# A two-layer transformer block on one core: a new order of its early steps and of attention's four sets

## The chip, the cores and the metric

The kernel runs on one core of a Trainium2 chip. The metric is the device time of one execution in microseconds. Lower is better.

## The reference

Activations are x, 1024 rows of 256 (two batches of 512). There are six residual additions, each behind a layer norm:

```python
x = x + 0.5 * ghost_ffn(layernorm(x))      # F0: weights are lut[idx], 16 values, 688 wide
x = x + attention(layernorm(x))            # A: sparse attention, 128 heads
x = x + 0.5 * ghost_ffn(layernorm(x))      # F0 again, the same weights
x = x + 0.5 * hadamard_ffn(layernorm(x))   # F1: 1024 wide
x = x + mamba(layernorm(x))                # M: chunked scan
x = x + 0.5 * hadamard_ffn(layernorm(x))   # F1 again
```

The ghost network is `silu(x @ lut[gate].T) * (x @ lut[up].T)`, times `lut[down].T`. Attention keeps for each head only the 32 largest and the 32 smallest keys and their values, and takes a softmax over `q * key` of the one or the other group by the sign of q. The Hadamard network transforms its input and its hidden activations by a Walsh-Hadamard matrix (with random signs) before the products with W_up, W_gate and W_down, and scales the columns.

## The kernel before, in words

The program is one list of steps, `schedule()`. Each engine walks the whole list and issues, in that order, its own part of each step; semaphores alone tie the engines together. So the list fixes the order of work in every engine's queue, and a wait in front of an instruction holds up all that is behind it on that engine. A phase is a pair of network and batch: phases 0 and 1 are F0 of batch 0 and 1, 2 and 3 are attention, 4 and 5 are F0 again, 6 and 7 F1, 8 and 9 M, 10 and 11 F1.

**A phase's frame.** `stats` (VectorE: mean and variance, L1144 to L1149), `rstd` (GpSimd: one power, L793), `xhat` (VectorE: normalised rows, L1160), `front` (TensorE transposes, L1505; ScalarE copies them, L878 or L880; from phase 4 on VectorE also writes the low part, L1169), then for the networks one `unit` per 128 hidden columns (TensorE gate and up, L1560; ScalarE silu, L927; VectorE product, L1306), `tail` (TensorE: the down product, L1649; it can be cut by halves j of the rows and by hidden tiles m) and `resid` (VectorE adds to X, L1203). The unit's PSUM banks are 0 to 3, two at a time, shared with `foldug`.

**Lookups.** `look` j, step 0 to 3 (VectorE, L1115 to L1132) turns a piece of the indices into weights, five pieces in all. A unit of phase 0 or 1 waits until its piece is there (`ghost_w`). In the same list stand the first units and the eight `foldug` steps (TensorE: Hadamard products for W_up and W_gate, L1666, two matrix products each; ScalarE scales and copies, L964).

**Down projection of F1.** GpSimd's `butterfly` (behind the norm of phase 6) adds and subtracts whole tiles of WDN into BUTTER. `folddn` 0 to 3, among the units of phase 6, multiply BUTTER by the 128x128 Hadamard matrix on TensorE (L1675, one matrix product each), scale rows on ScalarE and columns on GpSimd (L800). The matrix product is recorded as two instructions.

**Attention.** There are four sets n (batch n // 2, half of the heads n % 2) of four quads i. For each set:
- `proj`: TensorE projects keys (k), values (v) or queries (q) (L1516), ScalarE copies (L910, L916, L917). Each projection has one of banks 0 to 3. `qt` and `qm` are a second form of the queries and its sign.
- `keys` n, r: VectorE finds eight largest keys a round, four rounds (L1221, L1222, L1224). `turn`: two transposes of the values (L1259). `hots`: one-hot rows of the indices found (L1237 to L1249). `perm`: TensorE, ScalarE and GpSimd (L818) spread the keys.
- `cast` n, 0 and 1: ScalarE rounds the values to bf16 (L1009) and GpSimd subtracts (L728, L730): three bf16 parts. Cast n, 0 waits for the second gather of set n - 1.
- `lay`: ScalarE lays the one-hots out (L998), then SyncE moves them by four DMAs (L638).
- `gather` n, 0 and 1: TensorE, 48 small matrix products each (L1574). `values`: VectorE picks the 32 values (L1270, L1275, L1285).
- for each quad `arg` (TensorE, four score products in banks 0 to 3, L1595; ScalarE four exponentials, L942) and, a quad later, `pv` (TensorE weighted sums, L1607; ScalarE copies, L949). An exponential's buffer has two turns. `ot` (TensorE turns, L1617; ScalarE, L1016), `combine` (VectorE reciprocal, L1296; GpSimd five products, L745 to L749), `oT` (L1701), then the tail and `resid`.

The loop over n and i issues arg, ot, pv of the quad before, and then `steps[(n, i)]`.

**Split of the ghost weights.** For phases 4 and 5 each weight piece is cut into a high and a low part. `gsplit` m, 0 to 6: ScalarE's `high_ghost` rounds piece m into HIGHG and copies piece m - 1 back (L889, L893); VectorE's `low_ghost` subtracts (L1175). They wait for each other by `g_high`, `g_low`, `g_split`. Units of phase 4 wait for `g_split`.

## Time and profile before

| what | us |
|---|---|
| median of three runs | 667.75 |
| lowest and highest | 663.71, 672.28 |
| the profiled execution | 673.95 |
| its span, first to last instruction | 671.8 |
| TensorE busy in it | 593.2 (88%) |
| VectorE busy | 386.0 (57%) |
| ScalarE busy | 214.7 (32%) |
| GpSimd busy | 187.3 (28%) |

The span is what the profile's times count from; 2.15 us of the profiled execution lie around it. That execution is 6.2 us above the median. Its mean granted TensorE clock is 0.919, where 1.00 is 2.4 GHz and 0.50 is 1.2 GHz. PE is TensorE, PEld its weight loads, DVE VectorE, ACT ScalarE, POOL GpSimd, SP SyncE. In a timeline "x8" counts instructions that follow each other, and the bracket behind a line is the engine's idle time before it and what ended it.

### The profile page before, as it was taken

How to read it: one execution, taken by the hardware profiler on the slowest of the kernel's cores; microseconds unless marked ns; L12 is line 12 of the kernel's file. 1: busy time of each engine (PE TensorE's matmuls, PEld its weight loads, DVE VectorE, ACT ScalarE, POOL GpSimd, SP SyncE). 2: the span in 40 equal slices, each digit the busy share in tenths (PEclk: the TensorE clock that was granted, in tenths of full speed). 3: DMA queues.
4: the chain of work that ended last, by engine and by line, in shares of the span. 5: the costliest groups of instructions: out<-in, count | busy, mean ns of one | idle time of the engine just before them, and what ended most of it. 6: DMA issues, size and time to landing. Idle time of an engine off the chain costs nothing.

```text
span 671.8 us, 7049 instructions
## 1 busy us (share of the span) xinstructions
PE 593.2 (88%) x2500; PEld 375.6 (56%) x2500; DVE 386.0 (57%) x703; ACT 214.7 (32%) x373; POOL 187.3 (28%) x177
## 2 busy tenths in 40 slices
PE   0968989987979896999999999996977697999997
PEld 0423346472535553578777876772522453668886
DVE  5899982879197233324453168528589657554221
ACT  0411100646463655621345035700222701112120
POOL 0000003222133320331934019247170446431000
PEclk9979997967878966999999999997787799999999
DMA  8500200000000000000110000000000000000000
GB/s 329 176 0 1 70 0 1 0 17 16 2 8 9 17 1 0 1 1 0 35 48 1 1 0 1 0 1 0 0 0 1 1 1 0 0 1 1 31 1 31
DMA packets 7105, 13.56 MB, mean 20 GB/s; under 512 B 2032, under 2 KB 5152, under 8 KB 6432
## 3 DMA queue, kind: packets, MB, share of 16 engines
q1 hardware_dynamic: 4480, 7.83, 3.6%
q10 hardware_dynamic: 2592, 5.30, 2.1%
q8 instruction: 20, 0.33, 0.2%
q14 instruction: 13, 0.11, 0.1%
HBM read 11.03 MB, written 1.05 MB: 18 GB/s over the span
## 4 chain that ended last, share of the span: by engine, by line
PE 66%; DVE 17%; issue 7%; ACT 6%; DMA 2%; POOL 1%; SPq 1%; DVEq 0%; ACTq 0%; POOLq 0%
PE bank L1560 19%; PE bank L1649 17%; PE bank L1766 8%; PE bank L1516 4%; PE bank L1707 3%; PE bank L1574 3%; DVE U L1120 3%; PE bank L1725 2%; DVE U L1127 2%; PE bank L1505 2%; DVE U L1115 1%; DMA X<-in_x 1%; DVE XH L1160 1%; PE bank L1595 1%; DVE HT L1306 1%
## 5 line engine op out<-in xcount | busy, mean ns | idle before, releaser
L779 POOL TENSOR_TENSOR U<-HT,U 128x512 f32<-128x512 f32 x54 | 58.9, 1109 | 87.4 <-PE bank L1766 51.0
L1766 PE MATMUL bank<-U 128*128 128x512 f32 x96 | 53.8, 671 | 13.8 <-issue 7.2
L793 POOL TENSOR_TENSOR RSTD<-VEPS,NHALF 128x4 f32<-128x4 f32 x12 | 12.6, 1047 | 185.8 <-DVE VEPS L1149 185.7
L1560 PE MATMUL bank<-XTH,WUGH 128*128 128x512 f32 x128 | 57.0, 446 | 0.0
L1649 PE MATMUL bank<-WDN,HT 128*128 128x256 f32 x256 | 56.6, 379 | 0.0
L1560 PE MATMUL bank<-XT,WGHOST 128*128 128x512 f32 (+1 forms) x96 | 44.8, 617 | 10.4 <-DVE WGHOST L1132 8.9
L1310 DVE SCALAR_TENSOR_TENSOR HT<-bank,WSUG,SG 128x512 f32<-128x512 f32 x32 | 23.9, 750 | 51.6 <-PE bank L1560 44.1
L1649 PEld LDWEIGHTS bank<-WDN,HT 128*128 128x128 f32 x256 | 48.5, 190 | 8.0 <-issue 1.4
L1649 PE MATMUL bank<-WGHOST,HT 128*128 128x256 f32 (+1 forms) x192 | 50.0, 416 | 3.2 <-DVE WGHOST L1132 2.0
L1378 DVE TENSOR_TENSOR bank<-bank,U 128x512 f32<-128x512 f32 x54 | 37.5, 698 | 26.1 <-PE bank L1766 21.3
L1560 PE MATMUL bank<-XTL,WUGH 128*128 128x512 f32 x128 | 50.4, 394 | 0.0
L1560 PE MATMUL bank<-XTH,WUGL 128*128 128x512 f32 x128 | 50.3, 393 | 0.0
L1649 PEld LDWEIGHTS bank<-WGHOST,HT 128*128 128x128 f32 (+1 forms) x192 | 38.0, 205 | 15.5 <-issue 7.8
L931 ACT ACTIVATE SG<-bank,WSUG 128x512 f32<-128x512 f32 x32 | 22.0, 686 | 71.2 <-PE bank L1560 66.8
L1595 PE MATMUL bank<-U 32*128 32x512 f32 x128 | 32.8, 772 | 10.4 <-ACT HT L942 5.3
L1766 PEld LDWEIGHTS bank<-U 128*128 128x128 f32 x96 | 18.4, 207 | 39.6 <-issue 29.5
L1516 PE MATMUL bank<-XT,U 128*128 128x512 f32 x64 | 37.2, 726 | 3.2 <-ACT HT L942 2.1
L1203 DVE SCALAR_TENSOR_TENSOR X<-bank,X 128x512 f32<-128x512 f32 x20 | 13.8, 688 | 43.3 <-PE bank L1649 43.2
L1560 PEld LDWEIGHTS bank<-XT,WGHOST 128*128 128x128 f32 (+1 forms) x96 | 17.4, 187 | 36.7 <-issue 22.6
L927 ACT ACTIVATE SG<-bank 128x512 f32<-128x512 f32 (+1 forms) x24 | 14.3, 597 | 65.2 <-PE bank L1560 61.6
L1505 PE MATMUL bank<-CST,XH 128*128 128x128 f32 x96 | 16.2, 324 | 19.6 <-DVE XH L1160 19.6
L1574 PEld LDWEIGHTS bank<-U 128*128 128x128 bf16 x384 | 27.8, 162 | 8.7 <-issue 4.9
(209 smaller groups left out, 1114.6 us busy)
## 6 DMA issues: line engine op xcount, KB each, us to landing
U<-in_w_ug ACTq DMA_DIRECT2D x2, 1024.0 KB, 10.9
U<-in_w_in SPq DMA_DIRECT2D x1, 1344.0 KB, 5.5
U<-in_gu_idx SPq DMA_DIRECT2D x1, 1120.0 KB, 13.8
X<-in_x SPq DMA_DIRECT2D x2, 512.0 KB, 13.6
WDN<-in_w_dn ACTq DMA_DIRECT2D x2, 512.0 KB, 14.1
U<-in_w_qkv SPq DMA_DIRECT2D x1, 1024.0 KB, 4.9
U<-HT SPq DMA_DIRECT2D x16, 64.0 KB, 2.0
CST<-in_cst ACTq DMA_DIRECT2D x1, 892.0 KB, 12.0
```

Of the source, the lines that this page charges most:

```text
L779: nc.gpsimd.tensor_tensor(W[n % WBUFS].rearrange("p (h c) -> p h c", c=HP), xd, ft.unsqueeze(2).to_broadcast([P, NH, HP]), ALU.mult).then_ ...
L931: ins = nc.scalar.activation(SG[u % 2][:, :], src[:, :], ACT.Silu, scale=WSUG16[:, M1 + m:M1 + m + 1])
L1120: ins = nc.vector.tensor_scalar(sel[k].bitcast(i32), mask[0], LUTX[:, k:k + 1].bitcast(i32), LUTB[:, 2 * k:2 * k + 1].bitcast(i32), ALU.bi ...
L1310: ins = nc.vector.scalar_tensor_tensor(HT[b][:, m, :], src[:, :], WSUG16[:, m:m + 1], SG[u % 2][:, :], ALU.mult, ALU.mult)
L1378: nc.vector.tensor_tensor(heads(src[:, :]), heads(src[:, :]), spread(FQ, lv - 1, t), ALU.mult).then_inc(freed, 1)
L1505: ins = nc.tensor.transpose(dst[:, t * P:(t + 1) * P], XH[:, t, k * P:(k + 1) * P], IDENT)
L1516: ins = nc.tensor.matmul(dst[:, :], WQKV[:, k, at * P:(at + 1) * P], XT[b][:, k, :], start=(k == 0), stop=(k == KD - 1))
L1560: ins = nc.tensor.matmul(dst[0:rows, :], w, xt, start=(t == 0), stop=(t == len(terms) - 1))
L1574: ins = nc.tensor.matmul(dst[:, g * 32:(g + 1) * 32], ohb[:, gg], v3[k][:, :, :, gg], start=(k == 0), stop=(k == 2))
L1595: done(nc.tensor.matmul(dst[:, :], AW[n % 2][heads, i * P:(i + 1) * P], QS[b][s][heads, :], start=True, stop=True), "arg", n, i, quad)
L1649: ins = nc.tensor.matmul(dst[:, i * D:(i + 1) * D], lhs(2 * j + i), rhs, start=(m == 0 and i == 0), stop=(m == last and i == 1), skip_grou ...
L1766: done(nc.tensor.matmul(dst[:, :], GM4[:, t, lv, :], W[n % WBUFS] if lv else XDT[b][:, t, :], start=(t == 0 and lv == LEVELS - 1), stop=Tr ...
```

## The change

Four parts. The statistics of phase 0 move behind the third step of lookup 0, and its norm and front behind the fourth; the statistics of phase 1 move behind lookup 1's first step, its norm behind the second; folds are spread anew. The Hadamard products `folddn` stand in lookup 1 and work on WDN as loaded, ScalarE only copies their result, and the butterfly comes after them; the scaling by signs is a step of its own, at the old place, and reads BUTTER. Attention's steps have a new order, and tail (1, 0) of tiles 0 to 3 is moved up into the last lookup. The ghost weights' split is three VectorE instructions per piece, six pieces; ScalarE has no part in it.

```diff
-    out = look(0, [], norm(0) + folds(0, 1)) + [("stats", 1), ("xhat", 1)] + units(0, 0, 1) + [("front", 1)]
-    out += look(1, units(1, 0, 1) + folds(2), folds(3), folds(4), folds(5))
+    out = look(0, [], [], [("stats", 0)], [("xhat", 0), ("front", 0)] + folds(0))
+    out += look(1, [("stats", 1)], [("xhat", 1)] + units(0, 0, 1) + [("front", 1)] + folds(1, 2), units(1, 0, 1) + folds(3),
+                folds(4, 5) + [("folddn", i) for i in range(4)])
     out += look(2, units(0, 1, 2), units(1, 1, 2) + folds(6), units(0, 2, 3) + folds(7), units(1, 2, 3))
     out += look(3, units(0, 3, 4), units(1, 3, 4), units(0, 4, 5), units(1, 4, 5))
-    out += look(4, units(0, 5), [], units(1, 5), tail(0, m1=4))
-
-    out += tail(0, m0=4) + [("resid", 0)] + tail(1, m1=4) + [("stats", 2), ("xhat", 2), ("front", 2)]
-    out += proj(0, "k0") + tail(1, m0=4) + [("clear",)] + keys(0, 0, 1, 2, 3) + proj(0, "v00", "v01") + [("turn", 0)]
-    out += proj(0, "k1", "q0") + [("perm", 0), ("cast", 0, 0), ("hots", 0)] + proj(0, "v10", "v11") + [("lay", 0)]
-    out += [("resid", 1), ("stats", 3), ("cast", 0, 1), ("xhat", 3)] + proj(0, "q1") + [("qt", 0), ("qm", 0)]
+    out += look(4, units(0, 5), [], units(1, 5), tail(0, m1=4) + tail(1, 0, 0, 4))
+
+    out += tail(0, m0=4) + [("resid", 0), ("stats", 2)] + tail(1, 1, 0, 4) + tail(1, m0=4) + [("xhat", 2), ("front", 2)]
+    out += [("resid", 1), ("stats", 3)] + proj(0, "k0") + [("xhat", 3), ("clear",)] + keys(0, 0, 1, 2, 3) + [("front", 3)]
+    out += proj(0, "v00", "v01") + [("turn", 0)] + proj(0, "k1", "q0") + [("perm", 0), ("cast", 0, 0), ("hots", 0)]
+    out += proj(0, "v10", "v11") + [("lay", 0), ("cast", 0, 1)] + proj(0, "q1") + [("qt", 0)] + proj(1, "k0")
+    out += keys(1, 0, 1) + [("qm", 0)] + keys(1, 2, 3)
 
     steps = {
-        (0, 0): [("gather", 0, 0), ("front", 3), ("gather", 0, 1)] + keys(1, 0, 1) + [("values", 0)] + proj(1, "k0"),
-        (0, 1): keys(1, 2, 3) + [("turn", 1), ("cast", 1, 0), ("hots", 1), ("perm", 1)] + proj(1, "v00") + [("lay", 1)],
-        (0, 2): [("cast", 1, 1)] + proj(1, "v01") + keys(2, 0, 1),
-        (0, 3): [("gather", 1, 0)] + proj(1, "k1") + keys(2, 2, 3),
-        (1, 0): [("gather", 1, 1)] + proj(1, "v10") + [("values", 1), ("turn", 2), ("cast", 2, 0), ("hots", 2)],
-        (1, 1): [("cast", 2, 1), ("lay", 2), ("perm", 2)] + proj(1, "v11") + keys(3, 0, 1) + [("combine", 0)] + keys(3, 2, 3),
-        (1, 2): [("gather", 2, 0)] + proj(1, "q0") + [("turn", 3), ("hots", 3)],
-        (1, 3): [("gather", 2, 1)] + proj(1, "q1") + [("qt", 1), ("values", 2), ("qm", 1), ("lay", 3), ("cast", 3, 0)],
-        (2, 0): [("cast", 3, 1)],
-        (2, 1): [("combine", 1), ("perm", 3), ("gather", 3, 0)],
-        (2, 2): [("gather", 3, 1), ("gsplit", 0), ("gsplit", 1)],
-        (2, 3): [("values", 3), ("oT", 0)] + end(2) + [("stats", 4), ("xhat", 4), ("gsplit", 2), ("gsplit", 3)],
+        (0, 0): [("gather", 0, 0), ("gather", 0, 1), ("turn", 1), ("cast", 1, 0), ("hots", 1), ("lay", 1)] + proj(1, "v00", "v01")
+                + [("cast", 1, 1), ("values", 0)],
+        (0, 1): [("perm", 1)] + proj(1, "k1") + keys(2, 0, 1),
+        (0, 2): [("gather", 1, 0)] + keys(2, 2, 3) + [("turn", 2), ("hots", 2)],
+        (0, 3): [("gather", 1, 1), ("cast", 2, 0), ("lay", 2)] + proj(1, "v10") + [("values", 1), ("cast", 2, 1)],
+        (1, 0): proj(1, "v11") + [("perm", 2)] + keys(3, 0, 1),
+        (1, 1): proj(1, "q0") + keys(3, 2, 3) + [("combine", 0), ("turn", 3), ("hots", 3)],
+        (1, 2): [("gather", 2, 0)],
+        (1, 3): [("gather", 2, 1), ("lay", 3), ("cast", 3, 0)] + proj(1, "q1") + [("qt", 1), ("values", 2), ("qm", 1), ("cast", 3, 1)],
+        (2, 0): [("gather", 3, 0), ("gather", 3, 1), ("values", 3), ("perm", 3)],
+        (2, 1): [("combine", 1), ("gsplit", 0), ("gsplit", 1)],
+        (2, 2): [("gsplit", 2), ("gsplit", 3)],
+        (2, 3): [("oT", 0)] + end(2) + [("stats", 4), ("xhat", 4)],
         (3, 0): [("gsplit", 4), ("gsplit", 5)],
-        (3, 1): [("front", 4), ("combine", 2), ("gsplit", 6)],
+        (3, 1): [("front", 4), ("combine", 2)],
     }
...
-        out += [("folddn", m - 2)] if 2 <= m < 6 else []
+        out += [("signs", m - 2)] if 2 <= m < 6 else []
...
             def butterfly():
 
-                pool.wait_ge(wdn_in, 32)
+                copied(pool, "folddn", 2)
+                copied(pool, "folddn", 3)
...
-                elif kind == "folddn":
+                elif kind == "signs":
 
                     i = at[0]
-                    copied(pool, "folddn", i)
+                    pool.wait_ge(signs_ready, i + 1)
...
                 elif kind == "folddn":
 
                     i = at[0]
+                    src = full(act, "folddn", i)
+                    nc.scalar.activation(WDN[:, 2 * i:2 * i + 2, :].rearrange("p m n -> p (m n)"), src[:, :],
+                                         ACT.Copy).then_inc(emptied("folddn", i), 1)
+                elif kind == "signs":
+
+                    i = at[0]
                     if i == 0:
                         act.wait_ge(small_in, 16 * 10)
-                    src = full(act, "folddn", i)
-                    link(nc.scalar.activation(WDN[:, 2 * i, :], src[:, 0:D], ACT.Copy, scale=SUDP[:, 2 * i:2 * i + 1]))
...
+                        act.wait_ge(butter, 2)
+                    both = BUTTER[i // 2][:, (i % 2) * 2 * D:(i % 2 + 1) * 2 * D]
+                    link(nc.scalar.activation(WDN[:, 2 * i, :], both[:, 0:D], ACT.Copy, scale=SUDP[:, 2 * i:2 * i + 1]))
...
-            def low_ghost(m):
+            def split_ghost(m):
+
                 at = ghost_tile(m)
-                dve.wait_ge(g_high, m + 1)
-                nc.vector.tensor_tensor(WGUL[:, at], WGU[:, at], HIGHG[m % 2][:, 0:at.stop - at.start],
-                                        ALU.subtract).then_inc(g_low, 1)
+                high = HIGHG[m % 2][:, 0:at.stop - at.start]
+                link(nc.vector.tensor_copy(high.bitcast(f32r), WGU[:, at]))
+                link(nc.vector.tensor_tensor(WGUL[:, at], WGU[:, at], high, ALU.subtract))
+                nc.vector.tensor_copy(WGUH[:, at], high.bitcast(f32r)).then_inc(g_split, 1)
...
                     if i == 0:
-                        pe.wait_ge(butter, 2)
+                        pe.wait_ge(wdn_in, 32)
                     dst = begin("folddn", i)
-                    done(nc.tensor.matmul(dst[:, :], HAD, BUTTER[i // 2][:, (i % 2) * 2 * D:(i % 2 + 1) * 2 * D],
+                    done(nc.tensor.matmul(dst[:, :], HAD, WDN[:, 2 * i:2 * i + 2, :].rearrange("p m n -> p (m n)"),
                                           start=True, stop=True), "folddn", i)
```

## Rows read from the trace of the kernel before

**Rows 1.** Windows by stretch: start:end, length, busy of each engine, granted clock, DMA.
```profile
98.00:120.00 22.00, 20.70 (x67) 14.69 (x68) 5.19 (x17) 2.54 (x5) 6.38 (x12) 0.77 0.00 1
140.00:157.00 17.00, 15.03 (x120) 10.39 (x124) 14.34 (x38) 3.09 (x7) 0.56 (x1) 0.53 0.01 1
157.00:258.00 101.00, 86.75 (x578) 45.84 (x570) 56.47 (x132) 54.20 (x95) 28.64 (x20) 0.85 0.04 9
258.00:278.00 20.00, 17.56 (x81) 8.96 (x82) 4.65 (x6) 15.50 (x32) 3.71 (x4) 0.68 0.00 0
278.00:450.00 172.00, 170.30 (x744) 129.69 (x745) 78.22 (x147) 61.73 (x106) 64.25 (x62) 1.00 0.03 9
```

**Rows 2.** Timeline of VectorE, lookups: start, length, engine, line, tiles, idle before.
```profile
10.87 1.41 DVE L1144 BATCH_NORM_STATS2 STAT<-X 128x6 f32<-128x256 f32 x4 [1.45 <-DMA X<-in_x]
...
26.60 0.69 DVE L1306 TENSOR_TENSOR HT<-bank,SG 128x512 f32<-128x512 f32 x1 [1.31 <-PE bank L1560]
...
51.33 0.68 DVE L1306 TENSOR_TENSOR HT<-bank,SG 128x512 f32<-128x512 f32 x1
```

**Rows 3.** Timeline of TensorE, lookups: units, folds.
```profile
28.15 3.67 PE L1560 MATMUL bank<-XT,WGHOST 128*128 128x512 f32 x8 [0.79 <-ACT XT L880]
...
31.66 7.12 PE L1666 MATMUL bank<-U,CST 128*128 128x512 f32 x16
...
45.12 8.99 PE L1560 MATMUL bank<-XT,WGHOST 128*128 128x512 f32 x16 [6.33 <-DVE WGHOST L1132]
```

**Rows 4.** Timeline of TensorE, tails of phases 0 and 1 and front 2.
```profile
89.05 7.17 PE L1649 MATMUL bank<-WGHOST,HT 128*128 128x256 f32 x32
...
98.26 16.33 PE L1649 MATMUL bank<-WGHOST,HT 128*128 128x256 f32 x48 [2.04 <-DVE WGHOST L1132]
...
114.43 1.04 PE L1505 MATMUL bank<-CST,XH 128*128 128x128 f32 x8
```

**Rows 5.** Timeline of VectorE, attention: first key search, values 1, turn 2, split.
```profile
119.74 0.69 DVE L1221 MAX8 U<-U 128x8 f32<-128x512 f32 x1 [9.68 <-ACT U L917]
...
184.91 0.76 DVE L1270 TENSOR_TENSOR HT<-bank,U 128x256 f32<-128x256 f32 x2 [9.19 <-PE bank L1574]
...
188.57 1.30 DVE L1259 STREAM_TRANSPOSE HT<-U 128x512 f32<-128x512 f32 x2
...
257.28 1.28 DVE L1175 TENSOR_TENSOR LOWS<-WGHOST,U 128x512 fp32r<-128x512 f32 x2
```

**Rows 6.** Timeline of ScalarE, attention: layout 0, split, exponentials.
```profile
134.49 1.98 ACT L998 ACTIVATE HT<-HT 128x1024 bf16<-128x1024 bf16 x1
...
258.00 0.63 ACT L893 ACTIVATE WGUH<-U 128x512 fp32r<-128x512 f32 x1 [8.11 <-DVE LOWS L1175]
258.53 2.04 ACT L942 ACTIVATE HT<-bank 128x512 f32<-128x512 f32 x4
```

**Rows 7.** Timeline of TensorE, attention to the first unit of phase 4.
```profile
140.66 3.63 PE L1574 MATMUL bank<-U 128*128 128x32 bf16 x48 [1.37 <-DMA U<-HT]
...
149.22 3.75 PE L1516 MATMUL bank<-XT,U 128*128 128x512 f32 x4
...
158.40 1.96 PE L1516 MATMUL bank<-XT,U 128*128 128x512 f32 x4
...
259.17 3.53 PE L1595 MATMUL bank<-U 32*128 32x512 f32 x8 [5.11 <-ACT HT L942]
...
277.88 0.50 PE L1560 MATMUL bank<-XTH,WGUH 128*128 128x512 f32 x1
```

**Rows 8.** Three lines of the source: nanoseconds min/median/max, first and last start.
```profile
L1246 DVE TENSOR_TENSOR HT<-U,CST x4: 1218/1644/3153, 130.7 to 208.9; 128x1024 bf16<-128x1024 f32 x4
...
L728 POOL TENSOR_TENSOR HT<-HT,U x4: 2120/2632/3107, 131.6 to 223.4; 128x1024 f32<-128x1024 f32 x4
...
L1675 PE MATMUL bank<-U,CST x8: 590/592/595, 351.6 to 363.8; 128*128 128x512 f32 x8
```

**Rows 9.** Group of combine's second product, 136 to 278 us: busy us, mean ns, idle.
```profile
L746 POOL TENSOR_TENSOR U<-U 128x512 f32<-128x512 f32 x3 | 3.9, 1289 | 0.2
```

More of the change, by code:

```diff
@@ L46, in schedule @@
 def schedule():
-    def norm(p):
-        return [("stats", p), ("xhat", p), ("front", p)]
     def units(p, m0=0, m1=None):
@@ L538, in program @@
         butter = sem("butter")
+        signs_ready = sem("signs_ready")
         fold_scaled = sem("fold_scaled")
@@ L546, in program @@
         w_split = sem("w_split")
-        g_high = sem("g_high")
-        g_low = sem("g_low")
         g_split = sem("g_split")
@@ L880, in take_xT @@
                         nc.scalar.activation(XT[b][:, k, :], src[:, :], ACT.Copy).then_inc(emptied("xT", p, k), 1)
-            def high_ghost(m):
-                if m == 0:
-                    act.wait_ge(v_turned, B * SETS)
-                if m < M0:
-                    at = ghost_tile(m)
-                    if m >= 2:
-                        act.wait_ge(g_split, m - 1)
-                    nc.scalar.activation(HIGHG[m % 2][:, 0:at.stop - at.start].bitcast(f32r), WGU[:, at], ACT.Copy).then_inc(g_high, 1)
-                if m:
-                    at = ghost_tile(m - 1)
-                    act.wait_ge(g_low, m)
-                    nc.scalar.activation(WGUH[:, at], HIGHG[(m - 1) % 2][:, 0:at.stop - at.start].bitcast(f32r), ACT.Copy).then_inc(g_split, 1)
             def high_weights(m):
@@ L968, in _ @@
                     i = at[0]
+                    src = full(act, "folddn", i)
[3 more added lines that the diff above has]
+                    i = at[0]
                     if i == 0:
                         act.wait_ge(small_in, 16 * 10)
-                    src = full(act, "folddn", i)
-                    link(nc.scalar.activation(WDN[:, 2 * i, :], src[:, 0:D], ACT.Copy, scale=SUDP[:, 2 * i:2 * i + 1]))
-                    nc.scalar.activation(WDN[:, 2 * i + 1, :], src[:, D:2 * D], ACT.Copy,
-                                         scale=SUDP[:, 2 * i + 1:2 * i + 2]).then_inc(emptied("folddn", i), 1)
+                        act.wait_ge(butter, 2)
+                    both = BUTTER[i // 2][:, (i % 2) * 2 * D:(i % 2 + 1) * 2 * D]
+                    link(nc.scalar.activation(WDN[:, 2 * i, :], both[:, 0:D], ACT.Copy, scale=SUDP[:, 2 * i:2 * i + 1]))
+                    nc.scalar.activation(WDN[:, 2 * i + 1, :], both[:, D:2 * D], ACT.Copy,
+                                         scale=SUDP[:, 2 * i + 1:2 * i + 2]).then_inc(signs_ready, 1)
                 elif kind == "clear":
@@ L977, in _ @@
                     nc.scalar.activation(NEGA[:, :], NEGA[:, :], ACT.Exp).then_inc(nega_ready, 1)
-                elif kind == "gsplit":
-                    high_ghost(*at)
                 elif kind == "wsplit":
@@ L1415, in _ @@
                 elif kind == "gsplit":
-                    if at[0] < M0:
-                        low_ghost(*at)
+                    split_ghost(*at)
                 elif kind == "wsplit":
```

## The prediction

> **What bounds the kernel now.** I read the busy time by stretch first. From 98 to 278 us (attention and what leads into it) TensorE's granted clock averages between 0.53 and 0.85 of full speed over most of the time and the engine also has gaps, while from 278 to 450 us it is busy throughout at clock 1.00 [rows 1]. So before 278 us an order can win time, and between 278 and 450 us only work taken off TensorE counts. The engines' timelines tell the rest. VectorE sets the end of the lookups: from 27 us on it has no gap. Before that it waits five times: 1.45 us for X, for the reciprocal root, for the second X, for the root again, and 1.31 us for a unit, some 5.7 us in all (the first and the last stand in [rows 2]). In attention no single engine is full. TensorE, ScalarE and VectorE hand work to each other in written order, and whoever stands first in a queue with an unmet wait stops what is behind it. Two such places are seen: TensorE idles 5.11 us before 259.17, waiting for ScalarE's exponentials, and ScalarE sits 8.11 us before 258.00 in the weight split, waiting for VectorE [rows 6, 7], whose subtraction stands behind the residual, the statistics and the norm of phase 4.
>
> **1. The first norms in the lookups.** Removed: the five waits, 5.7 us. Walk of the new order: lookup 0's third step runs while X lands (12.0), statistics to 14.1, fourth step to 16.2, norm 0 to 17.6, lookup 1's first two steps with statistics between them to 28.1, norm 1 to 29.4, unit (0,0) at once to 30.0, third step to 35.1. But VectorE next wants unit (1,0), and TensorE has now, behind norm 1: front 1 (1.1), folds 1 and 2 (4 folds took 7.12 us, so 3.5), a wait of 0.8 for bank 2 to be copied, then the unit, 3.6 [rows 3]. That is ready at 38.4: a new stall of 3.4 us. Lookup 1 ends at 42.9 where it ended at 45.1. Then TensorE has folds 3, 4, 5 (5.2 us) and the four Hadamard products of the down projection, which take half a fold each (one product for two), 3.4 us in all. It reaches unit (0,1) at 47.7 and ends it at 51.3. In the old order VectorE took this unit at 51.33 with no wait [rows 2]. So the lookups gain nothing by this walk: 0. Best case -2.2 (the unit is not late). Worst case: TensorE's gap ahead of norm 1 (unit (0,0) ends near 26.5, so 2.9 us) halves its clock. Units (0,1) and (1,1) took 8.99 us for twice the work of a 3.67 us unit, after a gap of 6.33 us [rows 3], and after a gap of only 2.04 the tails ran slow too [rows 4]. Then front and folds 1 and 2 cost twice, and the stall at 51.3 grows by 4 to 7 us. I take 0 and keep -2 and +7.
>
> **2. Down projection's Hadamard products.** What I paid for above is removed late: eight matmuls between 351 and 364 us [rows 8], which is half of a fold each, 8 x 0.43 = 3.4 us [rows 3, 8], inside a stretch where TensorE is nearly always busy at full clock [rows 1]. -3.4, all of it on the path. ScalarE's and GpSimd's scalings stay where they were and read SBUF instead of PSUM. GpSimd's butterfly now waits for ScalarE's copies, which are done 280 us earlier. Bounds: -3 to -3.6.
>
> **3. Phase 1's early tail.** TensorE ran out of tails at 96.22, waited 2.04 us for the last lookup, and then did 48 tail matmuls in 16.33 us, mostly at half clock; front 2 came at 114.43 [rows 4]. Now tail (1,0) fills the gap: 96.2 + 3.6 = 99.8, then 8 + 8 matmuls of phase 0 to 103.4, (1,1) to 107.0, and the last 16 to 110.6, where norm 2 (ready at 108.7) no longer matters. The 16 matmuls are half of the 32 that took 7.17 [rows 4]. Front 2 at 110.6 is 3.8 us earlier. Between front 2 and the first key search lay 119.74 - 114.43 = 5.3 us [rows 4, 5]. VectorE uses just this time for residual 1, statistics 3 and norm 3. Keys start at 115.9: -3.8. If the clock falls all the same: 0.
>
> **4. Attention's new order.** VectorE's part of a set (keys, turn, one-hots) is 134.49 - 119.74 = 14.75 up to ScalarE's layout, which takes 1.98; the gather starts 4.2 us after its end [rows 5 to 7]. A gather is 3.6 us at either clock, a projection 1.96 at full and 3.75 at half, values 3.65 after the second gather (184.91 to 188.57), a step's exponentials 2.04 [rows 5 to 7]. With keys at 115.9, gather (0,0) starts at 136.3 (before 140.66). VectorE is through with keys 1, turn 1 and one-hots 1 at 144.5 and with values 0 at 148.8. In the old order the second set's one-hots came only after values 0, and set 2's after values 1, at 190. This is the main gain: each set's search lies a quad or two earlier, so that gathers no longer wait for one-hots. If all ran at full clock, I get gather (1,1) ending at 165.3 (was 184.9), gather (3,1) at 206, phase 2's tail at 223.9, and unit (4,0) at 239.5, where it now starts at 277.88 [rows 7]. The wait at 254 to 259 is gone in it.
>
> The clock won't stay full. It was low for (1 - 0.53) x 2 x 17 + (1 - 0.85) x 2 x 101 + (1 - 0.68) x 2 x 20 = 59 of 138 us, 43% [rows 1]; behind the gathers from 140.66 on, the projection at 149.22 shows the price [rows 7]. TensorE's work other than gathers from 143 us on is about 59 us at full clock (seven projections 12, queries 2, arguments 16, weighted sums 16, turns 6, the rest 7). Low for 43% of it: +25, of which some 10 fall into waits for ScalarE that the full-clock walk holds. 239.5 + 15 = 255. A second walk, with half clock only for the 3.5 us behind each gather and 7 behind a pair, gives 251. I take 255: unit (4,0) 23 us earlier, 3.8 of it from part 3. Bounds: 239.5 (-38) and 268 (-10).
>
> **5. The split on VectorE alone.** Added to VectorE: two copies for each of six pieces, 128x512 mostly. No row shows this copy. Its nearest rows are ScalarE's own and the subtraction, 0.69 us for 128x512 (1.28 for two beside 257.28) [rows 5]; the low end is half of it. A piece costs 1.4 to 2.1 us, the first four 6 to 8.5 us. They lie behind combine 1 and ahead of residual 2, where VectorE waits for GpSimd's products, the output turn and the tail, some 12 us. Nothing is added to the path; ScalarE loses its 8.11 us stall. Without that cover the cost would be up to 8.5.
>
> One rule speaks against it. One-hots took 3.15 us instead of 1.22 and GpSimd's subtraction 3.11 instead of 2.12 when the two ran together [rows 8]. The new copies run beside GpSimd's combine 1, which is on the path to the output turn: at the ratio of these rows its five products, some 5.6 us by the 1.29 of its second [rows 9], would become 8.2. The Trainium skill (GPSIMD Engine Reference, Specifications) says that the two engines share SBUF interfaces and that VectorE's two-port modes contend, and VectorE: DVE Perf Modes (The perf-mode tier table) gives fp32 copies in SBUF such a mode, at twice the rate. By it the sum would be 2.6 us worse (644 instead of 641); without it nothing. I leave it in the range.
>
> **Sum.** 0 - 3.4 - 23 = -26.4 (part 3 is inside the 23). The profiled execution took 673.95 us (span 671.8); it would take 647.5. It stands 6.2 us above the median of 667.75, and I subtract from the median: 641.
>
> **The rivals.** (A) The forecast, 634 to 648. (B) The clock takes most of it: the back-to-back gathers of sets 0 and 3 keep the clock low, as it was from 140 to 157 (0.53 [rows 1]), and each projection's 3.75 holds up the arguments that share its bank. Attention gains 10 in place of 23: 654. For it: each gather was followed by a fall; against: now dense projections follow the first pair. (C) The lookups' stall: the clock falls in the gap before norm 1, +7: 648, and with a slightly worse attention 651. (D) Slower: the low clock lasts through attention. With all 59 us of TensorE's other work at half speed, unit (4,0) comes at 239.5 + 59 - 10 = 288, 10 later than now: 667.75 + 10 - 3.4 = 674. It decides against the change from the point where the low share passes some 80% of that work (38 + 3.4 + 10 of 59 us); it was 43%, and only 140 to 157 reached it. (E) The order doesn't do what it says: ScalarE's in-order cast of the next set waits for the gathers of this one, so sets stay in lockstep and only parts 2 and 3 count: -7, 661. Against it: the cast waits only 4 us in the walk, with exponentials already done. (F) The clock stays high nearly throughout: 626.
>
> **Numbers.** A 0.56, B 0.17, C 0.12, D 0.03, E 0.06, F 0.06. Range 629 to 657: it leaves out D, E and most of F. What this measurement can tell from no change is about 2%, the line at 654.4. Faster by more: A, C, F and half of B, 0.82; within: 0.15; slower: 0.03.
>
> **What would show it.** VectorE stalls ahead of unit (1,0) (some 3 us) and the lookups end near 98 us as before; no gap and clock 1.00 in the tails, keys at 116; gather (1,1) ending between 165 and 170; no ScalarE wait on the split; unit (4,0) near 255 with a low clock behind gathers; 278 to 450's stretch shorter by 3.4. Wrong if the lookups end past 102, or if unit (4,0) starts later than 265.

## The result, and the profile after

The changed kernel takes 648.31 us (median of four runs, 647.75 to 649.25). The kernel before took 666.33 us beside it (four runs, 663.71 to 672.28). The ratio is 0.9714, with a 95% interval of 0.967 to 0.9758: 2.9% faster, 18.0 us. The forecast was 641 with a range of 629 to 657. The time lies in the range, 7.3 us above the point. The profiled execution of the changed kernel took 647.75 us, with a span of 645.9. The profiled execution of before (673.95), like two of the last seven timed runs of before further down, counts as a slow one, more than 1.5% above the fastest of its kernel, so the second profile of before (663.08) stands beside it below.

The windows of the kernel after, with stretches that answer to those of [rows 1] (columns as there):

```profile
98.00:120.00 22.00, 17.32 (x73) 11.99 (x71) 12.33 (x28) 3.81 (x6) 5.73 (x4) 0.98 0.01 1
118.00:126.00 8.00, 4.17 (x11) 2.77 (x12) 7.90 (x14) 2.26 (x4) 4.09 (x11) 0.57 0.00 0
140.00:157.00 17.00, 15.36 (x120) 9.87 (x120) 15.92 (x39) 9.37 (x14) 3.93 (x2) 0.80 0.13 31
157.00:240.00 83.00, 76.16 (x548) 43.45 (x545) 55.74 (x110) 46.70 (x83) 25.42 (x18) 0.85 0.03 8
240.00:259.50 19.50, 18.33 (x108) 8.91 (x106) 9.92 (x24) 12.63 (x26) 4.41 (x5) 0.95 0.01 1
```

From 98 to 120 the clock is 0.98 where it was 0.77, and from 140 to 157 it is 0.80 where it was 0.53 (1.00 and 0.68 in the second profile of before). VectorE is busy for 15.92 of these 17 us where it was busy for 14.34: searches now stand where waits stood. A second row, 118 to 126, had no counterpart in the forecast: half of TensorE's time is idle there and its clock is at 0.57.

TensorE's timeline after has the milestones that the forecast named:

```profile
34.57 3.67 PE L1553 MATMUL bank<-XT,WGHOST 128*128 128x512 f32 x8 [0.87 <-ACT WUG L951]
...
89.98 22.36 PE L1642 MATMUL bank<-WGHOST,HT 128*128 128x256 f32 x96
112.27 1.09 PE L1498 MATMUL bank<-CST,XH 128*128 128x128 f32 x8
114.30 1.95 PE L1509 MATMUL bank<-XT,U 128*128 128x512 f32 x4 [0.94 <-ACT XT L880]
121.83 1.97 PE L1498 MATMUL bank<-CST,XH 128*128 128x128 f32 x8 [5.58 <-DVE XH L1152]
...
170.69 3.58 PE L1567 MATMUL bank<-U 128*128 128x32 bf16 x48
...
259.53 0.50 PE L1553 MATMUL bank<-XTH,WGUH 128*128 128x512 f32 x1
```

The 96 tail matmuls run without a gap from 89.98 on (the row at 98.26 of [rows 4] had waited 2.04), and front 2 starts at 112.27, not at 114.43. But then TensorE idles for 5.58 us before front 3, for VectorE's norm 3. Gather (1,1) ends at 170.69 + 3.58 = 174.3 (forecast: 165 to 170), and unit (4,0) starts at 259.53 (forecast: near 255; before: 277.88 [rows 7]).

VectorE's timeline after, from the lookups and the way into attention:

```profile
38.38 0.69 DVE L1300 TENSOR_TENSOR HT<-bank,SG 128x512 f32<-128x512 f32 x1 [3.74 <-PE bank L1553]
...
51.62 0.69 DVE L1300 TENSOR_TENSOR HT<-bank,SG 128x512 f32<-128x512 f32 x1 [2.41 <-PE bank L1553]
...
116.31 4.50 DVE L1152 TENSOR_SCALAR XH<-X,MV,RSTD 128x256 f32<-128x256 f32 x1 [1.12 <-POOL RSTD L793]
...
121.70 0.68 DVE L1215 MAX8 U<-U 128x8 f32<-128x512 f32 x1
```

The first stall of the lookups, 3.74 us at 38.38, is the one that was walked (3.4 at 38.4). The first key search starts at 121.70. Forecast was 115.9, before it was 119.74 [rows 5]. The third row says why: the first instruction of norm 3 takes 4.50 us, where all four of norm 2 take 1.38, before and after. GpSimd's timeline of the same kernel and moment:

```profile
115.27 1.01 POOL L793 TENSOR_TENSOR RSTD<-VEPS,NHALF 128x4 f32<-128x4 f32 x1 [6.68 <-DVE VEPS L1141]
116.23 3.51 POOL L714 MEMSET U<- 128x4096 bf16 x1
119.68 0.99 POOL L716 MEMSET U<- 128x512 f32 x2
120.72 1.80 POOL L721 MEMSET U<- 32x16 f32 x8
```

The step `clear` stands behind reciprocal root 3 in GpSimd's queue, and its condition (norm 2 is there) has long been met. So the memsets start at 116.23, 0.08 us ahead of the norm. The norm's first instruction ends at 116.31 + 4.50 = 120.81, 0.14 us after the large memsets (119.68 + 0.99 = 120.67).

The trace of before already had a small case of this. Its norm 3 stood behind the first searches, where no key search waited for it, and ran beside a subtraction of GpSimd. VectorE's timeline of the kernel before, then GpSimd's:

```profile
138.51 3.18 DVE L1160 TENSOR_SCALAR XH<-X,MV,RSTD 128x256 f32<-128x256 f32 x4 [1.12 <-POOL RSTD L793]
```

```profile
138.44 2.12 POOL L730 TENSOR_TENSOR U<-HT,U 128x1024 bf16<-128x1024 f32 x1
```

The four instructions took 3.18 us there, and not 1.38.

**Where the profiled 26 us went.** The span fell from 671.8 to 645.9, by 25.9. Keys start 1.96 later. From there to unit (4,0) it is 259.53 - 121.70 = 137.8 us and was 277.88 - 119.74 = 158.1: 20.3 less. The rest can be cut into windows that hold the same work. First before, then after:

```profile
278.00:372.60 94.60, 93.29 (x420) 72.70 (x421) 40.35 (x80) 33.66 (x59) 37.71 (x30) 1.00 0.04 15
...
452.60:572.60 120.00, 95.32 (x262) 48.02 (x262) 84.86 (x142) 29.39 (x54) 56.99 (x52) 0.86 0.00 1
```

```profile
259.50:350.70 91.20, 89.98 (x416) 71.24 (x413) 40.27 (x80) 33.47 (x59) 38.08 (x30) 1.00 0.04 16
...
430.70:546.70 116.00, 92.56 (x262) 46.33 (x262) 83.60 (x142) 29.40 (x54) 56.96 (x52) 0.88 0.00 0
```

The first window of each ends at the first down product of phase 6. It is 3.4 us shorter: the Hadamard products have left it. The second one holds the scan of phases 8 and 9, which the change does not touch. It has the same 262 matmuls, but is 4.0 us shorter, at a clock of 0.88 in place of 0.86. That belongs to the two executions, not to the change: from the first down product of phase 6 to the end it is 299.2 us here before and 295.2 after, but 295.7 in the second profile of before. Against that second profile (span 660.9, keys at 112.75, unit (4,0) at 270.60) the change gives 15.0 us of span: keys start 8.95 later, from keys to unit (4,0) it is 20.0 less, then 3.4 and 0.5 less.

### The profile page after: what moved, and what is told of

The parts are those of the page before. It is cut to its first block, busy times and chain, and to the rows that moved or that the text cites. A ratio compares the mean times of both kernels' runs of the same rounds, so it can differ in the third digit from the quotient of the medians.

```text
span 645.9 us, 7057 instructions
## 1 busy us (share of the span) xinstructions
PE 577.3 (89%) x2500; PEld 369.5 (57%) x2500; DVE 398.4 (62%) x715; ACT 212.0 (33%) x365; POOL 189.0 (29%) x177
## 4 chain that ended last, share of the span: by engine, by line
PE 75%; DVE 13%; ACT 5%; issue 4%; POOL 1%; DMA 0%; DVEq 0%; SPq 0%; ACTq 0%; POOLq 0%
PE bank L1553 23%; PE bank L1642 18%; PE bank L1759 7%; PE bank L1509 5%; PE bank L1567 4%; PE bank L1700 3%; PE bank L1588 2%; PE bank L1718 2%; DVE XH L1152 2%; PE bank L1498 2%; DVE U L1112 2%; ACT U L929 1%; PE bank L1659 1%; PE bank L1600 1%; DVE U L1119 1%
## 5 line engine op out<-in xcount | busy, mean ns | idle before, releaser
L793 POOL TENSOR_TENSOR RSTD<-VEPS,NHALF 128x4 f32<-128x4 f32 x12 | 14.0, 1164 | 183.9 <-DVE VEPS L1141 183.8
L1759 PE MATMUL bank<-U 128*128 128x512 f32 x96 | 51.6, 643 | 15.2 <-issue 8.7
L1553 PE MATMUL bank<-XTH,WUGH 128*128 128x512 f32 x128 | 55.5, 434 | 0.0
L1642 PE MATMUL bank<-WGHOST,HT 128*128 128x256 f32 (+1 forms) x192 | 44.6, 386 | 1.1 <-DVE HT L1300 1.1
L1642 PEld LDWEIGHTS bank<-WGHOST,HT 128*128 128x128 f32 (+1 forms) x192 | 35.2, 189 | 10.7 <-issue 6.3
L1197 DVE SCALAR_TENSOR_TENSOR X<-bank,X 128x512 f32<-128x512 f32 x20 | 13.8, 690 | 43.6 <-PE bank L1642 43.6
L1509 PE MATMUL bank<-XT,U 128*128 128x512 f32 x64 | 35.3, 697 | 2.0 <-ACT XT L880 0.9
L1300 DVE TENSOR_TENSOR HT<-bank,SG 128x512 f32<-128x512 f32 (+1 forms) x24 | 16.4, 687 | 30.9 <-PE bank L1553 23.4
L1498 PEld LDWEIGHTS bank<-CST,XH 128*128 128x128 f32 x96 | 12.7, 161 | 32.6 <-issue 19.1
```

The lines of the kernel that those rows point to most:

```text
L1300: ins = nc.vector.tensor_tensor(HT[b][0:rows, m, :], src[0:rows, :], SG[u % 2][0:rows, :], ALU.mult)
L1498: ins = nc.tensor.transpose(dst[:, t * P:(t + 1) * P], XH[:, t, k * P:(k + 1) * P], IDENT)
L1509: ins = nc.tensor.matmul(dst[:, :], WQKV[:, k, at * P:(at + 1) * P], XT[b][:, k, :], start=(k == 0), stop=(k == KD - 1))
L1553: ins = nc.tensor.matmul(dst[0:rows, :], w, xt, start=(t == 0), stop=(t == len(terms) - 1))
L1642: ins = nc.tensor.matmul(dst[:, i * D:(i + 1) * D], lhs(2 * j + i), rhs, start=(m == 0 and i == 0), stop=(m == last and i == 1), skip_grou ...
L1759: done(nc.tensor.matmul(dst[:, :], GM4[:, t, lv, :], W[n % WBUFS] if lv else XDT[b][:, t, :], start=(t == 0 and lv == LEVELS - 1), stop=Tr ...
```

## The experiments

Each was timed beside the kernel before on one chip, but for the kernel before itself, of which there is one more execution. The first four shared their runs of before (median 668.07), the next ones too (668.68), and the last three (668.83). "Unit (4,0)" is its first start in the profiled execution.

| run | median us | ratio, 95% interval | first key search | unit (4,0) |
|---|---|---|---|---|
| the changed kernel again | 646.04 | 0.9672 (0.9612 to 0.9731) | 121.07 | 258.39 |
| clear behind norm 3 | 643.12 | 0.9641 (0.9587 to 0.9695) | 117.59 | 256.18 |
| attention in the old order | 655.54 | 0.9815 (0.9763 to 0.9866) | 117.21 | 272.31 |
| split on two engines | 655.36 | 0.9813 (0.9763 to 0.9863) | 121.97 | 267.26 |
| before, split on VectorE alone | 657.91 | 0.9826 (0.9772 to 0.988) | 117.58 | 262.99 |
| Hadamard products late | 648.52 | 0.9712 (0.967 to 0.9754) | 120.31 | 256.54 |
| unit (1,0) first | 647.03 | 0.9687 (0.9651 to 0.9724) | 120.35 | 258.78 |
| before again, one execution | 663.08 | none | 112.75 | 270.60 |
| old lookups | 648.64 | 0.9701 (0.9643 to 0.9759) | 119.31 | 256.04 |
| clear late, split early | 641.44 | 0.9598 (0.954 to 0.9657) | 117.84 | 252.74 |
| and unit (1,0) first | 641.24 | 0.9593 (0.9536 to 0.9651) | 115.83 | 251.76 |

**The changed kernel again.** No edit; the measure for the runs beside it.

> The changed kernel unaltered, as the base for the runs beside it. All theories: 648 us, within 1 us of its first timing. In its trace norm 3 takes some 5.4 us beside GpSimd's memsets, and the first key search starts near 121.7 us.

646.04 us, 22.0 less than before, where the first measurement had 18.0. The profile has the same places: the norm and its four instructions in 5.46 us, keys at 121.07.

**The memsets behind norm 3.**

```diff
-    pool.wait_ge(xhat_ready, T * (NORMS.index(2) + 1))
+    pool.wait_ge(xhat_ready, T * (NORMS.index(3) + 1))
```

> GpSimd's memsets (clear) wait for norm 3 and not for norm 2, nothing else is changed. Theory: the memsets beside norm 3 stretch its four instructions from 1.4 to 5.5 us, which delays the first key search by 4.1 us and leaves TensorE idle so long that its clock falls. Then norm 3 takes 1.4 us, keys start near 117.7, the clock stays at 1.00 from 118 to 126, and the time is 4 to 6 us below the changed kernel's: 643. Rival 1: the norm is slow for another reason (its X rows just written, the new order itself): norm 3 stays at 5 us and the time at 648. Rival 2: the four microseconds are won at the keys and lost again at a later wait (the memsets now run beside the first searches, or the gather waits for SyncE): 648 with keys at 117.7.

643.12, 2.9 us less than the changed kernel beside it; the ranges of the two (642.44 to 645.79 and 643.55 to 648.65) and their intervals overlap, so the size is not certain. What is clear is the trace. VectorE's timeline of this kernel, then GpSimd's, then TensorE's:

```profile
116.29 1.38 DVE L1152 TENSOR_SCALAR XH<-X,MV,RSTD 128x256 f32<-128x256 f32 x4 [1.12 <-POOL RSTD L793]
117.59 0.69 DVE L1215 MAX8 U<-U 128x8 f32<-128x512 f32 x1
```

```profile
117.82 3.51 POOL L714 MEMSET U<- 128x4096 bf16 x1 [1.57 <-DVE XH L1152]
```

```profile
117.73 1.09 PE L1498 MATMUL bank<-CST,XH 128*128 128x128 f32 x8 [1.50 <-DVE XH L1152]
118.66 6.60 PE L1509 MATMUL bank<-XT,U 128*128 128x512 f32 x15
```

The norm starts at the same time and takes 1.38 us, not 5.46, so GpSimd's memsets were the cause. Front 3 is at 117.73, not 121.83, and TensorE keeps its clock (1.00 from 118 to 126, busy 7.89 of 8 us). Keys start 3.5 us sooner than in the changed kernel beside it (121.07), and unit (4,0) 2.2 us sooner (256.18 for 258.39). The same memset of 3.51 us now runs beside the key searches, and MAX8 stays at its 0.69: it holds up a norm, but not a search.

**Attention in the old order.** The rest as in the changed kernel, the split's steps at their old places. Residual 1, statistics 3 and norm 3 go back behind the first searches too:

```diff
-        (0, 0): [("gather", 0, 0), ("gather", 0, 1), ("turn", 1), ("cast", 1, 0), ("hots", 1), ("lay", 1)] + proj(1, "v00", "v01")
-                + [("cast", 1, 1), ("values", 0)],
+        (0, 0): [("gather", 0, 0), ("front", 3), ("gather", 0, 1)] + keys(1, 0, 1) + [("values", 0)] + proj(1, "k0"),
...
```

> The changed kernel with the four sets' steps in the order of before; early tail, lookups, Hadamard products and the split on VectorE alone stay. Theory: the order of the sets is the largest part. Keys start near 117.6 (no norm 3 ahead of them), and from keys to the first unit of phase 4 it takes 158 us as before less the 5 to 8 us of the split's stall, where the changed kernel takes 138; total near 660. Rival: the gain came from the stall in the split and the early tail, and the order gives little: 650 or less.

655.54, 9.5 us more than the changed kernel. (Its profiled execution was its longest, 660.35, so the 272.31 in the table is on the late side.) The order is worth some 9.5 us when the rest is there, with the delay of the first search that it brings counted in; with the memsets late the distance is 12.4 (655.54 to 643.12).

**The split on two engines, in the new order.** ScalarE's `high_ghost` and VectorE's `low_ghost` come back, with the seventh step:

```diff
-                    split_ghost(*at)
+                    if at[0] < M0:
+                        low_ghost(*at)
...
+                elif kind == "gsplit":
+                    high_ghost(*at)
...
```

> The changed kernel with the weight split on ScalarE and VectorE again, at the new places in the list, one closing step (gsplit 6) added. Theory: at these places ScalarE has room and VectorE isn't behind a norm, so the 8.1 us stall of before doesn't come back; ScalarE's copies add 0 to 2 us, and combine 1 on GpSimd takes 5.6 us again in place of 6.4, which gives 1 back: 647 to 650. Rival: ScalarE's waits for VectorE hold up the exponentials as before: 653 or more, with TensorE idle ahead of an argument product.

655.36, 9.3 more. The forecast had put only the 8.11 us stall of ScalarE [rows 6] on this part, and it lies inside attention's term. TensorE's timeline of this kernel shows where the time goes:

```profile
240.16 6.55 PE L1658 MATMUL bank<-WO,U 128*128 128x256 f32 x16 [3.58 <-ACT U L1036]
...
255.67 1.51 PE L1626 MATMUL bank<-CST,HT 128*128 128x128 f32 x8 [3.55 <-ACT U L1025]
```

And ScalarE's, ahead of the second of these waits:

```profile
250.25 0.66 ACT L891 ACTIVATE U<-WGHOST 128x512 fp32r<-128x512 f32 x1
250.77 0.66 ACT L895 ACTIVATE WGUH<-U 128x512 fp32r<-128x512 f32 x1
251.47 0.36 ACT L891 ACTIVATE U<-WGHOST 128x192 fp32r<-128x192 f32 x1
252.71 0.63 ACT L895 ACTIVATE WGUH<-U 128x512 fp32r<-128x512 f32 x1 [0.88 <-DVE LOWS L1184]
253.25 2.04 ACT L944 ACTIVATE U<-bank 128x512 f32<-128x512 f32 x4
255.16 0.79 ACT L1025 ACTIVATE U<-bank 128x320 f32<-128x320 f32 x2
```

Read from the bottom: TensorE waits for the copy at 255.16, which stands behind four exponentials, which stand behind two pieces of the split, which wait for VectorE's subtraction, which stands behind residual and norm. One piece costs ScalarE 1.3 us, but the copy behind it pays for all of the queue. From 240 to 259.5 TensorE's clock is 0.76 here, and 0.95 in the changed kernel.

**Before, with the split on VectorE alone.** The other side of the same question: the old order, the old lookups, and only `split_ghost` of the change.

```diff
-                    if at[0] < M0:
-                        low_ghost(*at)
+                    split_ghost(*at)
...
-                elif kind == "gsplit":
-                    high_ghost(*at)
...
```

> The kernel before with one edit: the ghost weights' split is VectorE's alone, at the old places. Theory: ScalarE's stall of 8.1 us and TensorE's idle 5.1 us ahead of the third set's last products go, and the half clock behind them: 5 to 10 us faster than before, 658. Rival: the next wait (the norm of phase 4, front 4) is late by nearly as much, and only 0 to 3 us are won: 664.

657.91, 10.8 less than before (668.68). Alone it gives 10.8, undone it costs 9.3: it is a saving of its own, about as large as the order. TensorE's timeline of this kernel has no 5.11 us wait as the row at 259.17 of [rows 7]; scores and weighted sums follow each other:

```profile
246.85 1.14 PE L1594 MATMUL bank<-U 32*128 32x512 f32 x8
...
256.01 1.14 PE L1594 MATMUL bank<-U 32*128 32x512 f32 x8
257.08 1.06 PE L1606 MATMUL bank<-U 128*32 128x512 f32 x8
258.08 2.39 PE L1594 MATMUL bank<-U 32*128 32x512 f32 x8
```

This kernel and the one with attention in the old order differ in the lookups, the Hadamard products and the early tail alone. Their ratios are 0.9826 and 0.9815: these three parts together give nothing here that can be measured.

**Hadamard products late again.** `folddn` back in phase 6, the rest as changed:

```diff
-                folds(4, 5) + [("folddn", i) for i in range(4)])
+                folds(4, 5))
...
-        out += [("signs", m - 2)] if 2 <= m < 6 else []
+        out += [("folddn", m - 2)] if 2 <= m < 6 else []
...
```

> The changed kernel with the four Hadamard products of the down projection back among the units of phase 6. Theory: they cost 3.4 us there and cost 2.4 us in the lookups (VectorE's stall before unit (0,1)), so undoing them makes it slower by only 1 us: 649, with the lookups ending 2.4 us earlier. Rival 1: they are hidden in the lookups: slower by the full 3.4 us, 651.7. Rival 2: the lookups gain more than 3.4 by their leaving: 647 or less.

648.52, ratio 0.9712: no difference that the intervals tell from the changed kernel. From unit (4,0) to the end this profile has 646.2 - 256.5 = 389.7 us. Over all the profiled executions, the eight with the products early have 384.7 to 387.2 there, the five with them late 388.0 to 393.9. From unit (4,0) to the first down product of phase 6 the two groups are sharper: 91.2 to 91.3 us and 94.6 to 94.8. So the late saving is real, 3.4 us; but the 3.7 us in the lookups show too, in keys that start 0.8 to 1.4 us later in the changed kernel than here. In this run TensorE's gap of 2.86 us ahead of norm 1 was followed by folds 1 and 2 at half clock (5.29 us for 3.6) and a stall of 5.42 us on VectorE: the +7 of the forecast's third case does occur in part, and costs nothing that the time shows.

**Unit (1,0) ahead of folds 1 and 2.**

```diff
-    out += look(1, [("stats", 1)], [("xhat", 1)] + units(0, 0, 1) + [("front", 1)] + folds(1, 2), units(1, 0, 1) + folds(3),
+    out += look(1, [("stats", 1)], [("xhat", 1)] + units(0, 0, 1) + [("front", 1)], units(1, 0, 1) + folds(1, 2, 3),
```

> The changed kernel with unit (1,0) ahead of folds 1 and 2 on TensorE. Theory: VectorE's stall of 3.7 us before unit (1,0) goes, but TensorE's queue up to unit (0,1) is as long as before (it sums to 22 us from norm 1), so the stall moves there, and the lookups end within 1 us of where they did: 648 (-1 to 0). Rival: the stall is worth what it shows and 3 to 4 us are won: 644.5.

647.03, the same as without. VectorE's timeline of this kernel:

```profile
34.75 0.69 DVE L1300 TENSOR_TENSOR HT<-bank,SG 128x512 f32<-128x512 f32 x1 [0.18 <-PE bank L1553]
...
50.27 0.69 DVE L1300 TENSOR_TENSOR HT<-bank,SG 128x512 f32<-128x512 f32 x1 [4.71 <-PE bank L1553]
```

The stall has not gone but moved: 3.74 + 2.41 us became 0.18 + 4.71, 1.3 us less. TensorE has that much work to do before unit (0,1), in whatever order.

**The kernel before, once more.** No edit, one execution. It asks how much of the gain in the tails lies in the one execution that the forecast was read from.

> The kernel before, unaltered, for a second trace of it. All theories: 664 to 668 us. It tells whether the half clock in the tails from 100 to 110 us and the clock after 434 us are the same in every execution, or were dear in the first profiled one, which was 6 us above the median.

663.08. TensorE's timeline of this execution:

```profile
96.28 11.41 PE L1649 MATMUL bank<-WGHOST,HT 128*128 128x256 f32 x48 [1.45 <-DVE WGHOST L1132]
107.53 1.04 PE L1505 MATMUL bank<-CST,XH 128*128 128x128 f32 x8
```

The same 48 matmuls that took 16.33 us in [rows 4] take 11.41 here, and front 2 starts at 107.53, not at 114.43. From the first key search to unit (4,0) it is 270.60 - 112.75 = 157.9 us, as in the first profile (158.1). So attention is steady between executions of the kernel before, and the way into it is not. The spans of the two differ by 10.9 us: 2.0 lie ahead of the last lookup instruction (97.48 and 95.50), 4.9 between it and front 2, 0.1 up to the first search, 0.3 in attention, 0.1 in phases 4 and 5 and 3.5 behind the first down product of phase 6.

**Old lookups.** First norms, folds and Hadamard products all as before; the early tail, the order and the split as changed:

```diff
-    out = look(0, [], [], [("stats", 0)], [("xhat", 0), ("front", 0)] + folds(0))
-    out += look(1, [("stats", 1)], [("xhat", 1)] + units(0, 0, 1) + [("front", 1)] + folds(1, 2), units(1, 0, 1) + folds(3),
-                folds(4, 5) + [("folddn", i) for i in range(4)])
+    out = look(0, [], [("stats", 0), ("xhat", 0), ("front", 0)] + folds(0, 1)) + [("stats", 1), ("xhat", 1)] + units(0, 0, 1) + [("front", 1)]
+    out += look(1, units(1, 0, 1) + folds(2), folds(3), folds(4), folds(5))
...
```

> The changed kernel with the lookups' part undone whole: first norms, folds and Hadamard products stand where they stood before; early tail, attention's order and the split stay. Theory: the moved norms win nothing. In the lookups of before the end hangs on when X lands (95.5 us with X at 9.6, 97.5 with X at 10.9), in the changed ones on TensorE's queue (97.8 each time); from 89 us on TensorE's tails fill its time in both. So this one is 1 us faster to 1 us slower than with the Hadamard products late alone (648.5), and within 3 us of the changed kernel. Rival: the five removed waits are worth their 5.7 us, and this one is at 651 or more.

648.64, ratio 0.9701: the two lookup parts of the change together give nothing that can be measured. In the profile unit (4,0) comes at 256.04, 2.4 to 3.5 us sooner than in the changed kernel's two (258.39 and 259.53), and the way from there to the first down product is 3.4 us longer.

**The split's first four pieces ahead of values 3**, on top of the late clear:

```diff
-        (2, 0): [("gather", 3, 0), ("gather", 3, 1), ("values", 3), ("perm", 3)],
-        (2, 1): [("combine", 1), ("gsplit", 0), ("gsplit", 1)],
-        (2, 2): [("gsplit", 2), ("gsplit", 3)],
+        (2, 0): [("gather", 3, 0), ("gather", 3, 1)] + [("gsplit", m) for m in range(4)] + [("values", 3), ("perm", 3)],
+        (2, 1): [("combine", 1)],
```

> The kernel with the late memsets, and besides the first four pieces of the weight split ahead of values 3, where VectorE waits 4.8 and 2.7 us for the gathers. Theory: away from GpSimd's combine 1 a copy takes 0.4 us and not up to 1.4, and combine 1's five products take 5.6 us and not 6.4, so the output turn and all behind it come 1 us earlier: 642, with values 3 not later. Rival: the four pieces run beside GpSimd's cast and delay values 3 by 1 to 2 us: 644 to 645.

641.44, 1.7 us less than the late clear alone (ratios 0.9598 and 0.9641 from different runs of before, with intervals that overlap). In the changed kernel the pieces run beside combine 1. VectorE's timeline there:

```profile
229.90 1.34 DVE L1170 CAST WGUH<-U 128x512 fp32r<-128x512 f32 x1
231.17 0.95 DVE L1168 CAST U<-WGHOST 128x512 fp32r<-128x512 f32 x1
232.15 1.61 DVE L1169 TENSOR_TENSOR LOWS<-WGHOST,U 128x512 fp32r<-128x512 f32 x1
233.80 1.45 DVE L1170 CAST WGUH<-U 128x512 fp32r<-128x512 f32 x1
235.16 0.41 DVE L1168 CAST U<-WGHOST 128x512 fp32r<-128x512 f32 x1
```

and GpSimd's beside it:

```profile
229.40 1.56 POOL L746 TENSOR_TENSOR U<-U 128x512 f32<-128x512 f32 x1
230.93 0.91 POOL L747 TENSOR_TENSOR U<-U 128x256 f32<-128x256 f32 x1
231.91 1.30 POOL L748 TENSOR_TENSOR U<-U 128x512 f32<-128x512 f32 x1
233.29 1.67 POOL L749 TENSOR_TENSOR U<-U 128x512 f32<-128x512 f32 x1
```

Take the end of GpSimd's product and add the copy's own 0.4: 230.96 + 0.4 against 231.24 measured, 231.84 + 0.4 against 232.12, 234.96 + 0.4 against 235.25. Each copy that starts beside a product ends as if it had begun when the product was over. With the pieces early GpSimd is alone in combine 1:

```profile
225.56 0.72 POOL L744 TENSOR_TENSOR U<-U 128x256 f32<-128x256 f32 x1 [7.63 <-DVE U L1289]
...
229.69 1.35 POOL L748 TENSOR_TENSOR U<-U 128x512 f32<-128x512 f32 x1
```

Combine 1 then takes 231.04 - 225.56 = 5.5 us; in the changed kernel it is 234.96 - 228.54 = 6.4. TensorE's wait for its last product falls from 1.55 us to 0.67. From keys to unit (4,0) it is 134.9 us, and with the late clear alone 138.6.

**All three together:** clear late, split early, unit (1,0) first.

> Late memsets, early split and unit (1,0) ahead of folds 1 and 2 together. Theory: the sum of the three, 3 + 1 + 0.5 below the changed kernel: 641 to 642. Rival: TensorE's clock falls at other places when the gaps move, and the sum is not there: 644 or more.

641.24 (640.82 to 642.0), ratio 0.9593: 5 to 7 us below the changed kernel's two medians (646.04, 648.31), and not to be told from the version without unit (1,0) first (641.44). Its norm 3 takes 1.38 and the first key search is at 115.83, as the forecast had it for the changed kernel.

## Why the prediction was right, and where it was wrong

**Attention's new order (part 4): the mechanism and its size.** From keys to unit (4,0) the forecast was 255 - 115.9 = 139.1 us; it is 137.8. The undone order costs 9.5 and the undone split 9.3, so most of the gain is this stretch. The clock did not take it: granted 0.80 from 140 to 157 and 0.85 to 240. The size is in part luck. The walk took a clock that is low for 43% of TensorE's other work; by the windows of [rows 1] and of their counterparts after it was low for 40 of the 139.5 us from 120 to 259.5, 28%. By the walk's own sum that is 5 to 8 us less than forecast (an estimate from these windows), which other waits took up again. Two small slips change nothing: 115.9 + 20.92 (119.74 to 140.66 in [rows 5, 7]) puts gather (0,0) at 136.8, not 136.3, and case D's 51.4 of 59 us is 87%, not 80%. Cases B, D and E of the rivals needed a lower clock or a lockstep and have no support in these rows.

**The split (part 5): nearly right that it adds nothing to the path, and too small in what it takes away.** "ScalarE loses its 8.11 us stall" is seen, but the text gave it no term of its own. Its own worth, 9 to 11 us, is about half of attention's. The cost of a copy lay between the bounds (0.35 to 0.69) when VectorE was alone, 0.36 to 0.43, and above them beside combine 1. The rule that was weighed had combine 1 at 8.2; it took 6.4 where 5.5 is its time alone, so +0.9 and not +2.6. It was VectorE that paid: its copies took 0.95 to 1.45. TensorE waited 1.55 us for combine's last product at 235.01. So the pieces did add to the path, some 1 us, which the early split gives back.

**The step that failed: part 3, "VectorE uses just this time for residual 1, statistics 3 and norm 3. Keys start at 115.9: -3.8."** It was +2.0. Front 2 came at 112.27 for 110.6: 1.7 of the miss. The other 4.1 are the 4.50 us of norm 3's first instruction, and the late clear gives them back: in it the whole norm takes 1.38 and keys start at 117.6. The forecast walked VectorE's queue and not what GpSimd has at that moment, though norm 3 had taken 3.18 us beside GpSimd in the trace that it was read from. GpSimd's timeline of the kernel before:

```profile
110.20 3.51 POOL L714 MEMSET U<- 128x4096 bf16 x1 [1.56 <-DVE XH L1160]
```

There the memsets ran in VectorE's 9.68 us of idle time ahead of the first search [rows 5], and hurt nobody. The early residual 1 and norm 3 fill that idle time. The Trainium skill (SBUF — State Buffer, "SBUF: two separate sides") says that the port pair that VectorE shares with GpSimd is an exclusive lock, taken for a whole instruction by whichever starts first, and that VectorE needs it in a two-port mode or, against a GpSimd instruction that reads SBUF, with two inputs there. The Trainium skill (VectorE: DVE Perf Modes, The perf-mode tier table) has fp32 `tensor_scalar` in SBUF in such a mode, at 2x. By that rule norm 3 is held until GpSimd's memset of 3.51 us is over at 119.74. The trace agrees that it is held for whole instructions, and shows more: the norm did not get in between two of them. It ended at 120.81, behind the two memsets of 512 as well. MAX8, with one input, kept its 0.69 beside the same memset when that ran late.

**Down projection's Hadamard products (part 2): right in its place.** The stretch from unit (4,0) to the first down product of phase 6 is 3.4 us shorter, as worked out. On the whole time it can't be told from nothing, because their 3.7 us in the lookups are in part paid for ahead of attention.

**The first norms (part 1): right, 0.** The walk's stall came at its place and size (3.74 at 38.38), unit (0,1)'s product at 51.62 (51.3). The lookups' last instruction starts at 97.85, and before at 97.48. In the kernel before's other execution it starts at 95.50, though: there X was in SBUF 1.3 us sooner (statistics at 9.56, not 10.87 [rows 2]). So 0 is on the kind side, but the experiment that undoes this part together with part 2 measures none of it.

**The sum.** The forecast of the profiled execution was 647.5 and it took 647.75, which is luck: +2.0 for -3.8 on the way in, and 4.0 in the scan that nothing of the change explains. What missed the median was the last step, "It stands 6.2 us above the median of 667.75, and I subtract from the median". The changed kernel's profiled execution is 0.6 us below its median (647.75 and 648.31), the one of before was 6.2 above. A gain read from a long execution and taken off the median counts twice whatever the walk removes that the median does not have. Against the short execution of before (663.08) the change gives 10.9 us less than against the long one: 15.3 and 26.2. Between medians it is 18 to 22. Which losses made the first execution long is not settled. Half clock in the tails alone is not it: the kernel of before with the split on VectorE alone was profiled at its median (657.62 and 657.91) and has the same 16.33 us for 48 tail matmuls. But its keys start at 117.58, 2.2 us before the first profile's 119.74.

What stays open: what the early tail gives by itself was not tried. All ten profiles with it had a clock of 0.95 to 1.00 from 98 to 120; of three with tail (1,0) as before, two had 0.77 and 0.78 and one had 1.00. From the start of the last lookup instruction to front 2 the ten have 13.8 to 14.4 us, the two 17.0 and the one 12.0. With the early tail 16 more matmuls stand ahead of front 2, so it costs front 2 some 2 us where the clock would have stayed full, and wins some 3 where it would not.

## What to carry to other kernels

Before you move VectorE's work to an earlier place, look at what GpSimd has in flight there: a single fp32 norm instruction of 0.4 us took 4.5 behind three memsets, and waiting with the memsets brought the first search 3.5 us forward and the median 2.9 us down. Take copies off an engine whose queue others wait for, even if they cost another, idle engine more: the split gave 9 to 11 us for two more copies of each of six pieces on VectorE. Take a forecast gain off the execution that it was read from; where that one is far from the median, ask first which of its losses the median doesn't have.
